# Attention and mixture-of-experts layer: projection remainders moved between engines, projections in halves, row maxima in one transfer

### What does this kernel compute?

```python
# x: (2, 1024, 256)
q = (x @ Wq).reshape(B, T, 16, 16).transpose(0, 2, 1, 3)
k = (x @ Wk).reshape(B, T, 4, 16).transpose(0, 2, 1, 3)    # repeated to 16 heads
v = (x @ Wv).reshape(B, T, 4, 16).transpose(0, 2, 1, 3)
att = jnp.einsum('bhqd,bhkd->bhqk', q, k) * scale + alibi + causal
att = jax.nn.softmax(att, axis=-1)
y = jnp.einsum('bhqk,bhkd->bhqd', att, v)
x = layernorm(x + y @ Wo)
# then top-1 of 8 experts with a shared expert beside it
x = layernorm(x + shared(x) + routed(x))
```

### What does the change do?

Four things change, all but the last in the front. (1) For the eight jobs that go to DRAM, ScalarE copies the whole fp32 result from PSUM into one of four buffers (`full0`); GpSimd forms the remainder from that copy, ScalarE casts it (also for the two jobs whose cast VectorE made), and GpSimd forms the low part, one job behind the remainders. A bank is free for the next job once it is copied. Value transposes of these jobs read the same copy. (2) A projection's two matmuls are issued apart, with two row-max tiles between them and the others after; `values()` comes one job later. (3) Of the 15 tiles of unit 1 ahead of the first scores, 11 come before them and one after each of the four scores. (4) The row maxima go to their three partitions in one transfer instead of three; in the front it is issued before the last two stores.

```diff
@@ -80,7 +80,7 @@
 
 def first_tiles(n):
 
-    lots, i = len(JOBS) - FIRST_A, n - FIRST_A
+    lots, i = NJ - FIRST_A, n - FIRST_A
     return range(i * (NA - 1) // lots, (i + 1) * (NA - 1) // lots)
 
 
@@ -89,7 +89,9 @@
     (2, 1), (3, 1)]
 NJ = len(JOBS)
 DIRECT = 4
-FIRST_A, ACT_CASTS = 4, 6
+FULL = 4
+FIRST_A = 4
+FIRST_S = 11
 Q_AT, K_AT = (0, (3, 5), 4), (2, (0, 5), 1)
 A_TILES = row_max_tiles()
 NA = len(A_TILES) + 1
@@ -178,6 +180,7 @@
                   for n in range(DIRECT, NJ)}
         vT = tmp[NG * D:P, 3840:3840 + CH]
         rest0 = [tmp[:, 2304 + r * CH:2304 + (r + 1) * CH] for r in range(3)]
+        full0 = {n: tmp[:, (n - DIRECT) % FULL * CH:((n - DIRECT) % FULL + 1) * CH] for n in range(DIRECT, NJ)}
         yTc = [tmp[:, i * 1024:(i + 1) * 1024].rearrange("p (k t) -> p k t", k=KC) for i in range(3)]
         rdc = [tmp[0:NH, 3072 + i * CH:3072 + (i + 1) * CH] for i in range(2)]
         den = tmp[:, 4096:4096 + 256]
@@ -255,6 +258,7 @@
         s_prj, s_ph, s_pr, s_pm, s_pl, s_vT, s_vps, s_vev = (
             sem(n) for n in ("s_prj", "s_ph", "s_pr", "s_pm", "s_pl", "s_vT", "s_vps", "s_vev"))
         s_pw = sem("s_pw")
+        s_full, s_rest = sem("s_full"), sem("s_rest")
         s_copies, s_kw = sem("s_copies"), sem("s_kw")
         s_dir = [[sem(f"s_dir{i}{c}") for c in range(2)] for i in range(2)]
         s_one, s_seen = [sem(f"s_one{i}") for i in range(STEP)], sem("s_seen")
@@ -335,11 +339,7 @@
             def max_rows(u, i, last=False):
 
                 sp.wait_ge(s_amax, max_index(u, NA - 1, last) + 1)
-                n = HG * NQ
-                for p in range(3):
-                    sp.dma_start(Q6[i][p:p + 1, :, :].rearrange("o h t -> o (h t)")
-                                 .rearrange("o (a b) -> o a b", a=n),
-                                 mrow[p * n:(p + 1) * n, :]).then_inc(s_mrow, 16)
+                sp.dma_start(Q6[i][0:M_ROWS, :, :].rearrange("p h t -> p (h t)"), mrow[:, :]).then_inc(s_mrow, 16)
 
 
             def load_den(c):
@@ -447,6 +447,8 @@
                 store_k(c)
             load_rows(2)
             for n in range(DIRECT, NJ):
+                if n == NJ - 2:
+                    max_rows(0, 0)
                 sp.wait_ge(s_pl, n + 1)
                 c, k = JOBS[n]
                 b, col = c // 2, (c % 2) * CH
@@ -456,7 +458,6 @@
                     r, m, dst = b * NG * D, NG * D, kparts_d
                 sp.dma_start(dst[:, r:r + m, col:col + CH].rearrange("a r t -> r a t"),
                              parts0[n][0:m, :, :]).then_inc(s_pw, 16)
-            max_rows(0, 0)
             sp.wait_ge(s_kw, 64)
             sp.wait_ge(s_pw, 16 * (NJ - DIRECT))
             for u in range(NU):
@@ -508,26 +509,36 @@
 
             pe.wait_ge(s_wq, 16)
 
-            def job(n):
+            def job(n, kc):
 
                 c, k = JOBS[n]
-                pe.wait_ge(s_xT[c], 16)
-                if n >= 4:
+                if kc == 0:
+                    pe.wait_ge(s_xT[c], 16)
+                if kc == 0 and 4 <= n < 4 + DIRECT:
                     pe.wait_ge(s_pr, n - 3)
                     if JOBS[n - 4][1] == 2:
                         pe.wait_ge(s_vT, JOBS[n - 4][0] + 1)
-                for kc in range(KC):
-                    w = wq[:, kc, k * P:(k + 1) * P] if k < 2 else wkv[:, kc, :]
-                    mm = pe.matmul(ps[:, 4 + n % 4, :], w, xTc[:, c, kc, :], start=kc == 0, stop=kc == KC - 1)
-                mm.then_inc(s_prj, 1)
+                elif kc == 0 and n >= 4 + DIRECT:
+                    pe.wait_ge(s_full, n - 3 - DIRECT)
+                w = wq[:, kc, k * P:(k + 1) * P] if k < 2 else wkv[:, kc, :]
+                mm = pe.matmul(ps[:, 4 + n % 4, :], w, xTc[:, c, kc, :], start=kc == 0, stop=kc == KC - 1,
+                               skip_group_check=True)
+                if kc == KC - 1:
+                    mm.then_inc(s_prj, 1)
 
             def values(c):
 
-                pe.wait_ge(s_vT, c + 1)
+                n = JOBS.index((c, 2))
+                if n < DIRECT:
+                    pe.wait_ge(s_vT, c + 1)
+                    src = vT
+                else:
+                    pe.wait_ge(s_full, n + 1 - DIRECT)
+                    src = full0[n][NG * D:P, :]
                 if c >= 1:
                     pe.wait_ge(s_vev, c)
                 for t in range(TPC):
-                    mm = pe.transpose(ps[:, 3, t * NG * D:(t + 1) * NG * D], vT[:, t * P:(t + 1) * P],
+                    mm = pe.transpose(ps[:, 3, t * NG * D:(t + 1) * NG * D], src[:, t * P:(t + 1) * P],
                                       cf[NG * D:P, CF_ID + NG * D:CF_ID + P])
                 mm.then_inc(s_vps, 1)
 
@@ -558,7 +569,7 @@
                 k, i = u % STEP, u * (4 * GROUPS) + 4 * s + p
                 _, _, qi, kb, _, _ = prob_group(s)[p]
                 if s == 0 and p == 0:
-                    pe.wait_ge(s_mrow, u * 48 + 48)
+                    pe.wait_ge(s_mrow, u * 16 + 16)
                     pe.wait_ge(s_vs, u + 1)
                 pe.wait_ge(s_exp, i + 1)
                 o = ps[:, 4 + i % SB, :]
@@ -605,8 +616,8 @@
                             at += 1
                 assert not todo
 
-            def first_max(n):
-                for t in first_tiles(n):
+            def first_max(tiles):
+                for t in tiles:
                     if t in (0, HALF_A):
                         pe.wait_ge(s_dir[0][t // HALF_A], 16 * (HG + 1))
                     max_tile(0, 0, t)
@@ -614,18 +625,25 @@
             for n in range(NJ):
                 if n == 1:
                     pe.wait_ge(s_w0, 16 * 4)
-                job(n)
-                if n and JOBS[n - 1][1] == 2:
-                    values(JOBS[n - 1][0])
+                job(n, 0)
                 if n == FIRST_A + 1:
                     pe.wait_ge(s_one[0], 64)
                     pe.wait_ge(s_qk[0], qk_count(0))
                 if n > FIRST_A:
-                    first_max(n - 1)
-            first_max(NJ - 1)
-            some(max_stream(1)[:AHEAD], AHEAD)
+                    first_max(first_tiles(n - 1)[:2])
+                job(n, 1)
+                if n >= 2 and JOBS[n - 2][1] == 2:
+                    values(JOBS[n - 2][0])
+                if n > FIRST_A:
+                    first_max(first_tiles(n - 1)[2:])
+            first_max(first_tiles(NJ - 1))
+            pe.wait_ge(s_full, NJ - DIRECT)
+            todo = max_stream(1)[:AHEAD]
+            some(todo, FIRST_S)
             for p in range(4):
                 score(0, 0, p)
+                some(todo, 1)
+            assert not todo
             def spread(c):
 
                 pe.wait_ge(s_ch[c], 16 * (KC + 1))
@@ -852,6 +870,11 @@
                 ins.then_inc(s_vev, 1)
 
 
+            def cast(n):
+                m = P if JOBS[n][1] < 2 else NG * D
+                act.wait_ge(s_rest, n + 1 - DIRECT)
+                act.activation(parts0[n][0:m, 1, :], rest0[n % 3][0:m, :], ACT.Copy).then_inc(s_pm, 1)
+
             for n in range(NJ):
                 c, k = JOBS[n]
                 m = P if k < 2 else NG * D
@@ -863,17 +886,22 @@
                     act.activation(wide[n][0:m, high + 1:high + 3, :],
                                    wide[n][0:m, high:high + 1, :].broadcast_to([m, 2, CH]), ACT.Copy
                                    ).then_inc(s_copies, 1)
+                    if k == 2:
+                        if c >= 1:
+                            act.wait_ge(s_vps, c)
+                        act.activation(vT, ps[NG * D:P, 4 + n % 4, :], ACT.Copy).then_inc(s_vT, 1)
                 else:
                     act.activation(parts0[n][0:m, 0, :], ps[0:m, 4 + n % 4, :], ACT.Copy).then_inc(s_ph, 1)
-                if k == 2:
-                    if c >= 1:
-                        act.wait_ge(s_vps, c)
-                    act.activation(vT, ps[NG * D:P, 4 + n % 4, :], ACT.Copy).then_inc(s_vT, 1)
-                if n and JOBS[n - 1][1] == 2:
-                    put_values(JOBS[n - 1][0])
-                if n >= ACT_CASTS:
-                    act.wait_ge(s_pr, n + 1)
-                    act.activation(parts0[n][0:m, 1, :], rest0[n % 3][0:m, :], ACT.Copy).then_inc(s_pm, 1)
+                    if n >= DIRECT + FULL:
+                        act.wait_ge(s_rest, n + 1 - DIRECT - FULL)
+                        if JOBS[n - FULL][1] == 2:
+                            act.wait_ge(s_vps, JOBS[n - FULL][0] + 1)
+                    act.activation(full0[n], ps[:, 4 + n % 4, :], ACT.Copy).then_inc(s_full, 1)
+                if n >= 2 and JOBS[n - 2][1] == 2:
+                    put_values(JOBS[n - 2][0])
+                if n > DIRECT:
+                    cast(n - 1)
+            cast(NJ - 1)
 
             def weights(u, s):
                 for p in range(4):
@@ -977,22 +1005,19 @@
                                   ALU.max).then_inc(s_amax, 1)
 
             for n in range(NJ):
-                m = P if JOBS[n][1] < 2 else NG * D
```

(39 more changed lines are left out.)

### What did one profiled run look like?

The page is one execution under the profiler, slowest core; times in us unless marked ns, Lnnn a source line. Parts: engine busy times, 40 slices in busy tenths (PEclk is TensorE's granted clock), DMA queues, the critical chain, the costliest instruction groups (busy, mean ns, idle before and its releaser), DMA issues.

```text
span 537.8 us, 7413 instructions
## 1 busy us (share of the span) xinstructions
PE 502.4 (93%) x2510; PEld 245.8 (46%) x2510; DVE 302.8 (56%) x635; ACT 235.8 (44%) x472; POOL 177.6 (33%) x248
## 2 busy tenths in 40 slices
PE   5897999999999999997999999999999999999991
PEld 2343333433433333332353574566656666666651
DVE  1699898888888888884352751622223343333331
ACT  2632477677676767666566303200122232222220
POOL 4422132413131313131130420772024455455443
PEclk9998899999999999999899999999999999999997
DMA  7673452717161726266011700441132222212210
GB/s 231 117 203 95 79 176 56 199 40 193 68 178 75 193 82 185 89 195 166 20 44 55 257 14 0 128 147 40 59 98 60 68 64 75 70 60 78 61 39 29
DMA packets 36772, 54.92 MB, mean 102 GB/s; under 512 B 5551, under 2 KB 24835, under 8 KB 36628
## 3 DMA queue, kind: packets, MB, share of 16 engines
q1 hardware_dynamic: 29696, 30.96, 21.5%
q0 software_dynamic: 7040, 23.50, 14.0%
HBM read 34.76 MB, written 17.52 MB: 97 GB/s over the span
## 4 chain that ended last, share of the span: by engine, by line
PE 77%; DVE 12%; DMA 3%; POOL 2%; ACT 2%; issue 1%; SPq 1%; POOLq 0%; DVEq 0%; ACTq 0%
PE ps L804 15%; PE ps L576 11%; PE ps L551 10%; PE ps L718 9%; PE ps L565 9%; DVE mx L976 8%; PE ps L823 7%; PE ps L731 5%; PE ps L521 4%; PE ps L815 2%; PE ps L553 2%; DMA rden<-tmp 2%; POOL rows L1315 1%; PE ps L646 1%; PE ps L741 1%
## 5 line engine op out<-in xcount | busy, mean ns | idle before, releaser
L976 DVE TENSOR_REDUCE mx<-ps 128x1 f32<-128x512 f32 (+4 forms) x312 | 182.9, 642 | 29.0 <-PE ps L553 20.7
L883 ACT ACTIVATE probs<-ps 128x512 f32<-128x512 f32 x288 | 152.5, 604 | 80.6 <-PE ps L565 80.5
L551 PE MATMUL ps<-qk_or_dn 127*128 127x512 bf16 (+3 forms) x384 | 118.6, 335 | 6.2 <-DVE mx L976 4.6
L565 PE MATMUL ps<-qk_or_dn 127*128 127x512 bf16 x288 | 102.0, 383 | 4.2 <-DMA qk_or_dn<-mrow 2.8
L1282 POOL TENSOR_SCALAR_AFFINE_SELECT probs<-probs 128x512 f32<-128x512 f32 x64 | 40.5, 633 | 175.9 <-ACT probs L883 175.9
L804 PE MATMUL ps<-wgu,tmp 128*128 x184 | 82.9, 594 | 0.1
L576 PE MATMUL ps<-probs,Vs 128*32 128x512 f32 x576 | 77.6, 611 | 0.7 <-ACT probs L883 0.7
L551 PEld LDWEIGHTS ps<-qk_or_dn 127*128 127x128 bf16 x384 | 37.4, 98 | 81.6 <-DVE mx L976 65.1
L1193 DVE TENSOR_TENSOR tmp<-tmp,ps 128x512 f32<-128x512 f32 x23 | 15.8, 687 | 65.4 <-PE ps L804 65.4
L553 PE MATMUL ps<-cb 128*128 128x128 bf16 x256 | 51.4, 225 | 0.0
L804 PEld LDWEIGHTS ps<-wgu,tmp 128*128 128x128 f32 x184 | 33.3, 190 | 33.4 <-issue 33.3
(11 more groups left out here) (133 smaller groups left out, 493.6 us busy)
## 6 DMA issues: line engine op xcount, KB each, us to landing
wgu<-in_gu POOLq DMA_DIRECT2D x8, 1024.0 KB, 5.6
qk_or_dn<-qparts SPq DMA_DIRECT2D x36, 128.0 KB
yT<-yU SPq DMA_DIRECT2D x16, 256.0 KB, 2.4
qk_or_dn<-in_dn SPq DMA_DIRECT2D x8, 512.0 KB, 6.2
tmp<-xs SPq DMA_DIRECT2D x23, 128.5 KB, 2.2
qparts<-wgu SPq DMA_DIRECT2D x6, 384.0 KB, 3.3
xs<-rows POOLq DMA_DIRECT2D x1, 2056.0 KB, 11.4
probs<-in_xT SPq DMA_DIRECT2D x4, 512.0 KB, 6.3
```

The lines of the kernel that those rows point to most:

```text
L551: mm = pe.matmul(o, q, K6[k][0:KROWS, k0:k0 + w], start=True, stop=not masked)
L565: pe.matmul(o, K6[k][0:KROWS, kb * P:(kb + 1) * P], Q6[k][0:KROWS, :, qi * P:(qi + 1) * P], start=True, stop=True).then_inc(s_st, 1)
L883: act.activation(probs[:, 4 * (s % 3) + p, :], ps[:, 4 + (4 * s + p) % SB, :], ACT.Exp, scale=SCALE).then_inc(s_exp, 1)
L976: dve.tensor_reduce(o, ps[:, a_bank(u, t), 0:nh * w].rearrange("p (h w) -> p h w", h=nh), AX.X, ALU.max).then_inc(s_amax, 1)
```

### What were the times without the change?

| what | before |
|---|---|
| median time | 535.91 us |
| lowest time | 535.69 us |
| profiled execution, its own time | 539.53 us |
| its span in the profile | 537.8 us |
| mean granted clock of TensorE | 0.984 |
| TensorE (PE) busy | 502.4 us, 93% |
| VectorE (DVE) busy | 302.8 us, 56% |
| ScalarE (ACT) busy | 235.8 us, 44% |
| GpSimd (POOL) busy | 177.6 us, 33% |

### What happened to the run time?

New time over old: 0.984, so faster.

| | before | after |
|---|---|---|
| median time | 535.80 us (535.31 to 535.91, one run of 1031.34 aside) | 527.77 us (527.63 to 527.87) |
| profiled execution, its own time | 539.53 us | 527.63 us |
| its span | 537.8 us | 525.9 us |
| mean granted clock | 0.984 | 0.989 |

One thing has to be known before the two profiles are laid side by side: the profiled execution of the kernel before was 3.7 us longer than its timed ones, the one of after was not. The spans differ by 11.9 us; 8.0 of them are the change as timed.

The account below looks back on a forecast made before the run. The prediction took VectorE, busy 34.2 of 36.5 us, to set the pace up to the first score. Terms of 2.3 + 1 + 1 + 1.2 = 5.5 us off 535.9, less a little, gave 531 us, range 528 to 535 us.

Parts of the forecast that it names:

- the periods of one projection and five tiles: Up to the first score: seven periods, now 3.7 us each and at least 3.4, give 2 to 2.5 us.
- the earlier start: Start of the front: values() one job later frees TensorE of a vT copy wait; first tile may begin 1 us earlier.
- VectorE sets the pace: From 22.5 to 59 us: VectorE, busy 34.2 of 36.5 us, sets the pace up to the first score.
- the whole 4.5 us: Behind the first row-max tile: seven subtractions with their gaps leave VectorE, 4.5 us in all, not all expected as gain.
- the floor of 3.4 us: Periods before the first score: TensorE's projection of 1.93 us and five tiles of about 0.3 us make 3.4 us.
- The first scores between the last tiles: End of the front: scores placed between the last four tiles overlap with about 1 us of exponentials.
- the single transfer: Transfer of the maxima: saves two issues of 0.59 us, 1.2 us more, where a score waits in the last unit.
- The wait of 2.8 us in the last unit: Last unit: a score waits for the maxima once, 2.8 us; the single transfer's 1.2 us was taken from it.
- GpSimd and ScalarE have room: Up to the first score: GpSimd, busy 8.75 us, takes eight subtractions of 1.15 us; ScalarE, busy 9.35 us, the full copies.
- Kept behind the front: Behind 59 us: TensorE is busy 24.52 of 25 us, so an earlier start is kept.

### Why the prediction named the right direction and too small a gain

The main cause of the 8.0 us is that two engines held each other in the front, and the change relieved both: the projections in halves no longer starve VectorE of row-max tiles, and with the remainders on GpSimd VectorE has nothing but tiles to reduce, from an earlier start. These two parts together on the kernel before, and nothing else, took 529.21 us where the kernel before took 535.75 and the whole change 528.43: 6.5 of 7.3 us. Alone, GpSimd's remainders gained nothing clear of the noise (538.4 us beside 539.3, ratio 1.0017, 0.9984 to 1.005), and the halves with the later value transposes gained 3.6 us beside 539.3 us. Taken out of the changed kernel, either costs 3 to 4 us: 531.8 us with whole projections, 531.6 us with the remainders back on VectorE.

What failed in the prediction is the size of two terms of its sum, both of the front: 2.3 us for the periods of one projection and five tiles, which measured 3.28, and 1 us for the earlier start, which measured 2.6. Behind the first stands a floor for the period that was added up from busy times.

- **"VectorE sets the pace."** Right in its share, 34.2 of 36.5 us, and wrong as a guide. With the subtractions taken off VectorE but the projections whole, its tiles still came in groups of five 3.71 and 4.21 us apart, with 3.08 us of work in each; it was idle where it had subtracted. The time until the tiles of the first unit were done fell from 28.97 to 28.37 us only. With the projections in halves and the subtractions still on it, VectorE worked without idle time in periods of 3.59 us: only then did its load count. The prediction did name TensorE as the second bound, which kept it from claiming the whole 4.5 us.
- **The periods, forecast to save 2 to 2.5 us, saved 3.28.** Two numbers were off. The period before was taken as 3.72 us from one pair of rows; every second late one also holds value transposes and took 4.2 us. And the floor of 3.4 us was no floor: the period after is 3.28 us, VectorE's 3.09 us of work and 0.2 us idle. A group of matmuls is busy for longer than it keeps the next one waiting: a projection is 1.93 us busy and 1.72 us from start to start, a 512-column tile 0.38 us busy and 0.22 to 0.24 us from start to start. Also, the 36.5 us from which the prediction took 0.34 us a tile hold six projections, 24 matmuls, and not the seven that it subtracted; with six its sum gives 0.37 us, further from what the tiles took.
- **The first tile, forecast 1 us earlier, came 3.35 us earlier.** 0.8 us of it is an earlier arrival of the first inputs in that execution: TensorE's third projection ended at 14.28 us before and at 13.52 us after. Up to the first tile TensorE used to wait twice for ScalarE's value copy, 0.67 us each, and to run both sets of value transposes and six whole projections. The change takes out of that two waits of 0.67 us, one set of transposes (0.39 us) and half a projection (0.86 us), 2.6 us; the prediction counted one wait. With the transposes one job earlier in the changed kernel the first reduction came at 21.7 us instead of 19.2 to 20.2 us, and the kernel took 530.9 us.
- **The first scores between the last tiles, forecast 1 us, and the single transfer, forecast 1.2 us.** Together they brought 0.8 us, not 2.2: 528.4 us for the whole change, 529.2 us without the two, side by side. With only the scores behind all 15 tiles again the kernel took 529.2 us, 0.8 to 1.4 us more; on the kernel before, the order alone gained nothing that can be shown (ratio 1.0001, 0.9971 to 1.0031).
- **The wait of 2.8 us in the last unit, from which the 1.2 us were taken.** It was there in some executions and not in others. The kernel before ran at 535.6 to 535.8 us in some batches and at 539.2 to 539.4 in others, and its profile, from which the wait was read, belonged to the longer kind. There the last unit took 12.8 us, after the change 8.9. In the runs with which the prediction was compared the gain was 8.0 us, and the front gave 7.9 us between the two profiles, 0.8 of them by the earlier arrival, so at most about 1 us is left for the last unit. No profile of the kernel before caught the shorter kind; with the last unit's maxima sent first, which leaves no such wait, it took 535.49 us beside 535.75. In the longer kind the change gains 10.2 us (539.41 to 529.17). The single transfer alone gained 3.2 us there, since a shorter wait also spares the clock; the prediction had no term for that.
- **GpSimd and ScalarE have room: right.** Twelve low parts and eight remainders of 1.15 us kept their length, the last low part was done at 43.9 us, 6.8 us ahead of the first score, and GpSimd was busy 18.9 of 33.5 us.
- **Kept behind the front: right.** From the turned maxima of the second unit to those of the last every profile of every kernel has 167.9 to 168.0 us, and from the first use of the denominators to the end 275.8 to 276.0 us, in all but one (280.4 us, in an execution of 544 us; why is open).

The range began at 528 us and 527.77 us was measured. The two mis-sized terms, 1 us in the periods and 1.6 us in the start, outweigh the 1.4 us that the order of the scores and the single transfer fell short of theirs: together these make 6.7 us, where the comparison gave 8.0 us and a repeat of it in another batch 7.3. Not settled is the price of three transfers in the front of the changed kernel (529.67 us, against 527.77 and 528.43 in other batches), because the stretch behind the front varies by 1.9 us for one and the same kernel with the time at which TensorE's clock comes back.

### What carries over to other kernels?

That an engine is 94% busy is no proof that its work sets the time: look whether its groups are spaced by their own length or by something else's, and price the other engine from start to start, not by busy time. A producer that does one long piece of work lets its consumer run out of full buffers. Here cutting that piece gained 3.6 us alone and making the consumer's work smaller gained nothing clear of the noise alone, but both together 6.5 us: price two such parts together, since each hides what the other is worth. In a queue that executes in order, put the transfer that somebody waits for ahead of those that wait themselves, and if a profiled execution is longer than the timed ones, find the stretch that makes it so before reading waits from it.

### What did the runs show of the hardware?

In the kernel before, TensorE waited 2.8 us for one small transfer in the last unit, and the granted clock of 3 us soon after was 0.55; the last unit took 12.84 us. With the wait at 1.5 us, by the single transfer alone, it took 9.98 us, and without the wait 8.75 us. So the 2.8 us of wait, with the low clock behind it, cost 4.1 us.

The low stretch in the front, ahead of which TensorE was busy 1.35 of the 3 us from 45 us on, has no fixed length: in one profile of the changed kernel it was over by 51 us (granted 1.00 from 51 to 54 us), in another it lasted beyond 54 (0.50, then 0.70), which moved everything behind it by 1.9 us. The Trainium skill says in "TensorE: Matmul & The Clock Gate", Part 1, that the monitor which gates the clock runs freely and does not start with the kernel, so that the number of slow matmuls differs from run to run. The two profiles agree with it: 28.27 and 30.17 us for the same instructions. The same part of the Trainium skill gives a start-to-start time of 215.7 ns for a warm matmul of 512 columns; here it is 0.22 us, where the busy column says 0.38.

Two stores of 32 KB of denominators took 5.8 us to land from the end of the second issue while GpSimd's queue wrote 2.9 MB of zero rows and the core moved some 200 to 340 GB/s, and 4.3 us in the profile after, under the same writes. Why they land later in some executions than in others is open: the kernel before ran at 535.6 us in one batch and at 539.4 in another, with the same instructions.
